# Graph network on one core: in the last four layers the operand of the next layer is scaled and split tile by tile at its eviction, into the other of two homes

## The diff under test

The operand gets two homes that take turns: `H` for LAYER2 and LAYER3B, and `LOW_HIGH` for LAYER3A and LAYER3C, whose high parts lie where `HN` was and whose low parts lie where `X` was. As soon as a tile's dense result is kept, the next step scales it by `DINV` and writes its high part (`next_high`, ScalarE) and its low part (`next_low`, VectorE) into the home that the running pass does not read; the loops over 26 tiles between the passes go. In LAYER2 each tile of `X` is written to device memory (`spill`) before its place is taken, and in LAYER3C it is read back tile by tile (`load_x`). `BIAS`, `GAIN` and `SHIFT` get a second buffer, and the parameters and weights of a pass are loaded in the last step of the pass before. In the first tile of a pass the transpose and the dense product of the last tile before it are put at other blocks. The core of the diff:

```diff
...
         FKEEP = at("FKEEP", [P, NP], F32, h_at + 12 * NP)
+        XL = at("XL", [P, T, F], F32, h_at)
+        away = (hn_at - base) // 4
+        LOW_HIGH = at("LOW_HIGH", [P, away + T * F], F32R, base)
...
         def cut_source(p):
-            return {LAYER1: HN, LAYER2: ACC, LAYER3A: R, LAYER3B: HN, LAYER3C: HN}[p]
+            return {LAYER1: HN, LAYER2: ACC}[p]
+        IN_OTHER = (LAYER3A, LAYER3C)
+        def high_part(p, j):
+            return LOW_HIGH[:, bass.ds(away + j * F, F)] if p in IN_OTHER else H[:, j, 0:F]
+        def low_part(p, j):
+            return LOW_HIGH[:, bass.ds(j * F, F)] if p in IN_OTHER else H[:, j, F + ONE:HC]
+        def both_parts(p, j):
+            if p in IN_OTHER:
+                return bass.AP(LOW_HIGH, j * F, [[away + T * F, P], [away, 2], [1, F]])
+            return bass.AP(H, j * HC, [[T * HC, P], [F + ONE, 2], [1, F]])
+        def kept(p, t):
+            return R[:, t, :] if p == LAYER2 else NB[:, :]
+        def bias_of(p):
+            return BIAS_1 if p == LAYER3A else BIAS
+        def gain_of(p):
+            return GAIN_1 if p == LAYER3B else GAIN
+        def shift_of(p):
+            return SHIFT_1 if p == LAYER3B else SHIFT
...
             LAYER1: [],
-            LAYER2: [weight(w1), spread(BIAS, b1)],
-            LAYER3A: [weight(w2), spread(BIAS, b2), spread(GAIN, g1), spread(SHIFT, be1)],
-            LAYER3B: [weight(w3), spread(BIAS, b3), spread(GAIN, g2), spread(SHIFT, be2)],
+            LAYER2: [weight(w1), spread(BIAS, b1), spread(GAIN, g1), spread(SHIFT, be1)],
+            LAYER3A: [weight(w2), spread(BIAS_1, b2)],
+            LAYER3B: [weight(w3), spread(BIAS, b3), spread(GAIN_1, g2), spread(SHIFT_1, be2)],
             LAYER3C: [spread(GAIN, g3), spread(SHIFT, be3)],
         }
+        cuts_of = {LAYER0: 4, LAYER1: 4, LAYER2: 5, LAYER3A: 6, LAYER3B: 7}
...
             sp.wait_ge(dense_done, T * LAYER2)
-            for p in (LAYER2, LAYER3A, LAYER3B, LAYER3C):
+            for p in (LAYER2, LAYER3A, LAYER3B):
                 load_all(p, adjb)
+            def load_x(k):
+                if beyond(k.u):
+                    sp.wait_ge(out_ready, k.t - 1)
+                sp.dma_start(XL[:, k.t, :], adjf[k.t, :, 0:F]).then_inc(xl_in[k.s], 16)
+            load(LAYER3C, Tile(0, 0), adjb)
+            load(LAYER3C, Tile(0, 1), adjb)
+            sp.wait_ge(lo_used, PRIME + 2 * T * LAYER3C)
+            load(LAYER3C, Tile(1, 0), adjb)
+            load_x(Tile(0, 0))
+            load(LAYER3C, Tile(1, 1), adjb)
+            load_x(Tile(0, 1))
+            with sp.Fori(2, T // 2) as u:
+                for s in range(2):
+                    load(LAYER3C, Tile(u, s), adjb)
+                    load_x(Tile(u - 1, s))
+            load_x(LAST.prev())
+            load_x(LAST)
...
                     act.wait_ge(dense_kept, T * (p - 1) + j + 1)
-                if p in L3:
-                    nc.scalar.activation(hi_of(j), src[:, j, :], ACT.Copy, scale=DINV[:, j:j + 1]).then_inc(split_hi, 1)
-                else:
-                    nc.scalar.activation(hi_of(j), src[:, j, :], ACT.Copy).then_inc(split_hi, 1)
+                nc.scalar.activation(hi_of(j), src[:, j, :], ACT.Copy).then_inc(split_hi, 1)
+            def spill(p, k):
+                if p == LAYER2:
+                    act.wait_ge(row_ready, T * p + k.t + 1)
+                    act.wait_ge(split_lo, T * (p + 1) + k.t)
+                    act.dma_start(adjf[k.t, :, 0:F], X[:, k.t, :]).then_inc(x_out, 16)
+            def next_high(p, k):
+                act.wait_ge(dense_kept, T * p + k.t + 1)
+                nc.scalar.activation(high_part(p + 1, k.t), kept(p, k.t), ACT.Copy,
+                                     scale=column(DINV, k.t)).then_inc(split_hi, 1)
...
                     act.wait_ge(w_lo, 2)
+                elif p in L3:
+                    act.wait_ge(w_lo, cuts_of[p - 1])
+                    act.wait_ge(nst_ready, T)
+                    act.wait_ge(row_ready, T * (p - 1))
+                    act.wait_ge(dense_kept, T * (p - 1))
                 else:
...
                     act.wait_ge(par_in, par_count(p))
+                    if p in L3:
+                        act.wait_ge(dense_done, T * p)
                     whole, high = (W, WHI) if p == LAYER0 else (WONE, WONE_CUT[0])
...
                         return
+                    if p in L3 and not old:
+                        cross(p - 1, LAST)
+                        if p == LAYER3A:
+                            row(p - 1, LAST)
+                        next_high(p - 1, LAST.prev())
+                        hi(p, k.next(), 0)
+                        if p != LAYER3A:
+                            row(p - 1, LAST)
+                        turned(p - 1, LAST)
+                        spill(p - 1, LAST)
+                        next_high(p - 1, LAST)
+                        hi(p, k.next(), 1)
+                        return
                     if old:
                         cross(p, k.prev())
+                    if p in L3 and isinstance(k.t, int) and k.t == 1:
+                        weights_hi(p)
+                    if p in AFTER and p != LAYER3C and beyond(k.t - 1):
+                        next_high(p, k.prev().prev())
                     if new:
                         hi(p, k.next(), 0)
+                    elif p != LAYER3C:
+                        hi(p + 1, first, 0)
                     if p == LAYER0 and k.s == 1 and beyond(k.u):
...
                         turned(p, k.prev())
+                        spill(p, k.prev())
                     if new:
                         hi(p, k.next(), 1)
+                    elif p != LAYER3C:
+                        hi(p + 1, first, 1)
+                        params(p + 1)
                     if old:
...
                             dense_1(p, Tile(k.u - 1, 0))
-                    elif p in L3:
-                        weights_hi(p)
                 tiles(act, step)
-                if p <= LAYER1:
-                    continue
-                after = p + 1 if p + 1 in OVERLAP else None
-                if after:
-                    hi(after, first, 0)
-                    cut_some(after, 0, HB - 3)
-                cross(p, LAST)
-                if after:
-                    cut_some(after, HB - 3, HB)
-                    hi(after, first, 1)
-                    cut_some(after, HB, HB + 6)
-                row(p, LAST)
-                if after:
-                    cut_some(after, HB + 6, T - 4)
-                turned(p, LAST)
-                dense_1(p, LAST)
-                if after:
-                    cut_some(after, T - 4, T)
-                    params(after)
+            cross(LAYER3C, LAST)
+            dense_1(LAYER3C, LAST)
             act.wait_ge(out_done, 16 * T)
...
                 dve.wait_ge(z_ready, m + 1)
-                nc.vector.tensor_tensor(SUM2[:, :], SUM2[:, :], GAIN[:, :], ALU.mult).then_inc(zg_ready, 1)
+                nc.vector.tensor_tensor(SUM2[:, :], SUM2[:, :], gain_of(p)[:, :], ALU.mult).then_inc(zg_ready, 1)
                 dve.wait_ge(zg_ready, m + 1)
...
                         dve.wait_ge(row_kept, m)
-                    nc.vector.tensor_tensor(ROW[:, :], SUM2[:, :], SHIFT[:, :], ALU.add).then_inc(row_ready, 1)
+                    nc.vector.tensor_tensor(ROW[:, :], SUM2[:, :], shift_of(p)[:, :], ALU.add).then_inc(row_ready, 1)
                 else:
-                    nc.vector.tensor_tensor(SUM2[:, :], SUM2[:, :], SHIFT[:, :], ALU.add).then_inc(row_ready, 1)
+                    nc.vector.tensor_tensor(SUM2[:, :], SUM2[:, :], shift_of(p)[:, :], ALU.add).then_inc(row_ready, 1)
                     dve.wait_ge(row_ready, n + 1)
-                    nc.vector.tensor_tensor(X[:, k.t, :], SUM2[:, :], X[:, k.t, :], ALU.add).then_inc(out_ready, 1)
+                    dve.wait_ge(xl_in[k.s], 16 * (k.u + 1))
+                    nc.vector.tensor_tensor(XL[:, k.t, :], SUM2[:, :], XL[:, k.t, :], ALU.add).then_inc(out_ready, 1)
...
+                    dve.wait_ge(split_lo, T * (p + 1) + k.t)
                     dve.wait_ge(dense_done, T * p + k.t + 1)
-                    nc.vector.tensor_tensor(HN[:, k.t, :], pd[:, 0:F], BIAS[:, :], ALU.add).then_inc(dense_kept, 1)
+                    nc.vector.tensor_tensor(kept(p, k.t), pd[:, 0:F], bias_of(p)[:, :], ALU.add).then_inc(dense_kept, 1)
...
                 dve.wait_ge(split_hi, cuts_before(p) + j + 1)
-                if p in L3:
-                    nc.vector.scalar_tensor_tensor(out=lo_of(j), in0=src[:, j, :], scalar=DINV[:, j:j + 1],
-                                                   in1=hi_of(j).bitcast(F32), op0=ALU.mult,
-                                                   op1=ALU.subtract).then_inc(split_lo, 1)
-                else:
-                    nc.vector.tensor_tensor(lo_of(j), src[:, j, :], hi_of(j).bitcast(F32), ALU.subtract).then_inc(
-                        split_lo, 1)
```

(77 more changed lines are left out.)

## The computation

```python
# layer 2
h = jnp.maximum(_layernorm(x, axis=-1), 0.0)
node = h @ W1; hw = jnp.einsum('nc,kcf->nkf', h, W2)
x = x + jax.nn.relu(adj @ jnp.einsum('nk,nkf->nf', node, hw) + node @ b)
# layer 3
h = jnp.maximum(_layernorm(x, axis=-1), 0.0)
dinv = jnp.sum(adj, axis=-1) ** (-0.5)
A = adj * dinv[:, None] * dinv[None, :]
h1 = h @ W1 + b1
n1 = _layernorm(jax.nn.relu(A @ h1) + h1, g1, be1)
h2 = n1 @ W2 + b2
n2 = _layernorm(jax.nn.relu(A @ h2) + n1, g2, be2)
h3 = n2 @ W3 + b3
n3 = _layernorm(jax.nn.relu(A @ h3) + n2, g3, be3)
x = x + n3
```

## Where the time went without the edit

| | before |
|---|---|
| median of 3 runs | 2309.32 us |
| profiled execution | 2308.76 us |
| its span | 2306.9 us |
| TensorE busy (PE) | 2256.2 us, 98% |
| VectorE busy (DVE) | 1705.6 us, 74% |
| ScalarE busy (ACT) | 867.1 us, 38% |
| share of TensorE in the chain that ended last | 91% |
| share of VectorE in it | 3% |
| moved by DMA | 285.36 MB, mean 124 GB/s |

### One profiled run, no edit

The page is one execution under the profiler, slowest core; times in us unless marked ns, Lnnn a source line. Parts: engine busy times, 40 slices in busy tenths (PEclk is TensorE's granted clock), DMA queues, the critical chain, the costliest instruction groups (busy, mean ns, idle before and its releaser), DMA issues.

```text
span 2306.9 us, 42370 instructions
## 1 busy us (share of the span) xinstructions
PE 2256.2 (98%) x13827; PEld 1989.8 (86%) x13827; DVE 1705.6 (74%) x3397; ACT 867.1 (38%) x1147; POOL 373.4 (16%) x336
## 2 busy tenths in 40 slices
PE   8999999999999999999999999999999999989998
PEld 6899998999988888888888888878887888878887
DVE  6887878888876666666676666577777777778887
ACT  5444447777720000000013444444444444443332
POOL 5000002434300000000001222112221121212222
PEclk9999999999999999999999999999999999999999
DMA  3444443554310000001103444445553555536663
GB/s 136 143 150 147 156 152 116 167 177 162 119 44 19 19 10 19 10 19 33 45 0 134 167 158 162 149 148 175 171 168 134 171 167 172 166 128 206 205 206 120
DMA packets 55564, 285.36 MB, mean 124 GB/s; under 512 B 6432, under 2 KB 13120, under 8 KB 55360
## 3 DMA queue, kind: packets, MB, share of 16 engines
q1 hardware_dynamic: 49088, 278.62, 36.7%
q10 hardware_dynamic: 6400, 5.90, 0.8%
HBM read 281.08 MB, written 3.41 MB: 123 GB/s over the span
## 4 chain that ended last, share of the span: by engine, by line
PE 91%; DVE 3%; issue 1%; ACT 1%; DMA 0%; POOL 0%; ACTq 0%; POOLq 0%; DVEq 0%
PE bank L1315 30%; PE bank L1347 26%; PE bank L1354 20%; PE bank L1342 7%; PE bank L1343 7%; PE bank L1398 1%; DVE H L996 1%; DVE LO L874 1%; PE bank L1601 0%; DMA SHIFT<-in_be 0%; PE bank L1374 0%; POOL RSTD L495 0%; ACT H L621 0%; DVE RAW L866 0%; ACTq L637 0%
## 5 line engine op out<-in xcount | busy, mean ns | idle before, releaser
L1347 PE MATMUL bank<-H,HI 128*128 128x512 f32 x2704 | 676.1, 399 | 17.2 <-DVE H L996 12.1
L1347 PEld LDWEIGHTS bank<-H,HI 128*128 128x128 f32 x2704 | 496.5, 189 | 127.1 <-issue 16.6
L1354 PE MATMUL bank<-H,LO 128*128 128x256 f32 (+1 forms) x4056 | 545.8, 285 | 0.8 <-DVE LO L874 0.8
L1354 PEld LDWEIGHTS bank<-H,LO 128*128 128x128 f32 x4056 | 514.8, 189 | 14.4 <-DVE LO L874 1.5
L1315 PE MATMUL bank<-EHI,H 128*128 128x512 f32 x1664 | 521.7, 394 | 0.3 <-DVE ELO L1166 0.3
L495 POOL TENSOR_TENSOR RSTD<-VE,HALF 128x1 f32 (+1 forms) x130 | 236.6, 1820 | 1735.9 <-DVE VE L920 1735.9
L1176 DVE SCALAR_TENSOR_TENSOR ACC<-bank,NODE,ACC 128x256 f32<-128x256 f32 x806 | 352.2, 479 | 179.8 <-PE bank L1315 165.1
L1315 PEld LDWEIGHTS bank<-EHI,H 128*128 128x128 f32 x1664 | 312.6, 188 | 74.5 <-DVE ACC L1176 0.6
L527 ACT ACTIVATE HI<-RAW 128x1664 fp32r<-128x1664 f32 x156 | 248.5, 1594 | 256.8 <-PE bank L1347 167.2
L1342 PE MATMUL bank<-H,HI 128*128 128x258 f32 (+1 forms) x1326 | 327.3, 287 | 1.8 <-DVE H L1046 1.3
L1315 PE MATMUL bank<-ELO,H 128*128 128x512 f32 x832 | 327.6, 394 | 0.0
(11 more groups left out here) (171 smaller groups left out, 2161.1 us busy)
## 6 DMA issues: line engine op xcount, KB each, us to landing
RAW<-in_adjb SPq DMA_DIRECT2D x156, 832.0 KB, 4.5
RAWX<-in_adjb SPq DMA_DIRECT2D x52, 832.0 KB, 4.5
RAWY<-in_adjb SPq DMA_DIRECT2D x52, 832.0 KB, 4.6
RAWZ<-in_adjb SPq DMA_DIRECT2D x52, 832.0 KB, 4.5
EW<-in_e_w SPq DMA_DIRECT2D x16, 512.0 KB, 3.5
out<-X ACTq DMA_DIRECT2D x26, 128.0 KB, 2.2
X<-in_x SPq DMA_DIRECT2D x1, 2560.0 KB, 11.3
WONE<-in_w ACTq DMA_DIRECT2D x3, 256.0 KB, 4.7
```

The lines of the kernel that those rows point to most:

```text
L1347: mm = nc.tensor.matmul(pacc[s][:, :], lhs, both, start=begin, stop=end and j == HB - 1)
L1354: mm = nc.tensor.matmul(pacc[s][:, 0:w], LO[:, q, j * P:(j + 1) * P], H[:, q * HB + j, 0:w], start=False, stop=False, skip_group_check=True)
```

## On the chip

Change in run time: -1.5%.

The changed kernel takes 2274.68 us (median of 4 runs, 2273.47 to 2275.19) against 2309.94 us (4 runs, 2305.57 to 2311.09): a ratio of 0.985, 95% interval 0.9834 to 0.9865, or 35.3 us less. The profiled execution took 2275.19 us.

What follows compares the result with a forecast made beforehand. TensorE was taken to bound the last four passes, losing time only at hand-overs; 2309.3 - 34 for the hand-overs + 5 for the added VectorE instruction gave about 2280 us, range 2267 to 2299.

Steps and rivals of the forecast that it cites:

- the hand-overs between the passes: At the three changes of pass from LAYER2 to LAYER3C: TensorE loses about 41 us, of which 34 us would be gained.
- The loads: Loads of weights at the hand-overs: the change takes them out of these places; no size of their own was given.
- What remains at each change of pass: The last tile's chain: 1 us left at the first hand-over, 2 to 4 at each of the others, 7 in all.
- The charge of 5 us for the operation added to every tile: LAYER2, 3A and 3B: one 0.48 us VectorE instruction per tile, nearly free, charged 0.1 us for 50 tiles.
- Nobody waits for the transfers of X: Store and load of X: the transfers are small and nobody waits for them; nothing was charged.
- The way to the slower side: Added instruction overruns the idle time, delaying 75 dense products by 1 us: 75 us, near 2350 us; chance of slower 0.07.

## Afterwards

### Why the prediction was right, and which terms were off

**The main cause, as forecast: the hand-overs between the passes.** The forecast was that TensorE lost 41 us at the three changes of pass, that about 7 would remain, and that 34 us would be gained. Measured between the same tiles the three stretches fell from 44.1, 45.7 and 32.0 us to 33.7, 32.4 and 21.0, together 34.7 us; the whole kernel fell from 2309.9 to 2274.7. The reason also held in its core: with 26 VectorE operations of the split's form, whose results nobody reads, put back at two of the three changes, and the operand still split ahead of time, these two grew by 9.7 and 8.5 us and the kernel took 2294.4 us. What counted was less that TensorE found no operand than that the last tile's sum, norm, transpose and dense product queued behind the splitting of the other tiles. ScalarE's copies put back alone cost 5.9 and 5.8 us; both together cost 8.9 and 8.8, so the two run side by side. With both put back the two stretches were still 4.4 and 2.2 us shorter than before the change. By the starts of the tiles in the traces, TensorE stood about 3 us at each of them, before the change, until the first block of the operand was written, and 1.6 us more at the first of the two lies in the second tile of the new pass; neither was tried alone.

**The loads: their share hangs on where the weights are split.** The forecast counted the loads of weights among what cost time there. The trace of before shows them at work: VectorE split the weights ahead of the sum that the second tile of LAYER3B needed, that split waited for the load, and TensorE stood 1.79 us for the ROW that came of it, the row that is transposed (chain of waits, before: start us, us, what; then the wait of TensorE, timeline, before):

```profile
1791.93 4.73 DMA SHIFT<-in_be
1796.69 0.64 ACT WHI L643
1797.35 0.30 DVE WHI L1015
...
1797.96 0.43 DVE SUM L901
```

```profile
1803.84 0.44 PE L1398 MATMUL bank<-IDN,ROW 128*128 128x128 f32 x2 [1.79 <-DVE ROW L948]
```

The second tiles of LAYER3A and LAYER3B took 12.69 and 12.55 us before the change and 10.93 and 10.94 after it. Yet with the loads put back to their old place in the changed kernel nothing was lost (2273.7 us): the change also moved the weights' split behind the LO of that tile, where a load that lands late is hardly missed. The old place of the split was not tried alone.

**What remains at each change of pass: 3.0, 2.2 and 0.9 us** by the passes' own pace, against forecasts of 1, 2 to 4 and 2 to 4. The sum, 6.1, met the estimate of 7 by errors that cancel, which is luck. The first was high in the profiled execution because the last tile's low part waited for X to be stored; in the six kernels of the experiments the same three tiles took 31.6 to 32.0 us, which leaves about 1 us, as forecast. The third was estimated too high.

**The charge of 5 us for the operation added to every tile: the term that was off.** VectorE writes the next operand's low part in one operation of 0.48 us a tile. The forecast let it fill the 0.53 us for which VectorE stood idle in each tile, waiting for RSTD (GpSimd's reciprocal standard deviation), and charged 0.1 us a tile, since LAYER3B's pace showed little slack. Measured: LAYER3A +0.6 us and LAYER3B -1.2 us over 23 tiles each. Slower matmuls from the second home (last section) are enough for LAYER3A's 0.6 us. The idle time was not a gap to be filled; it was RSTD held up by LO, VectorE's long operation on two SBUF inputs. RSTD took 2.1 us or more where it began just after LO and 0.55 us where it began just before. The trace of before has both cases in LAYER2, first the one tile where RSTD is ahead, then the next (timeline: start us, us, what):

```profile
1246.01 0.55 POOL L495 TENSOR_TENSOR RSTD<-VE,HALF 128x1 f32<-128x1 f32 x1 [8.64 <-DVE VE L920]
...
1246.10 1.89 DVE L874 TENSOR_TENSOR LO<-RAW,HI 128x1664 fp32r<-128x1664 f32 x1
```

```profile
1256.61 1.89 DVE L874 TENSOR_TENSOR LO<-RAWZ,HI 128x1664 fp32r<-128x1664 f32 x1
1256.67 2.23 POOL L495 TENSOR_TENSOR RSTD<-VE,HALF 128x1 f32 x1 [10.11 <-DVE VE L920]
```

The operation put ahead of LO keeps LO back by 0.4 us, RSTD slips in (0.60 us in LAYER3A), and the idle 0.53 us is gone, so the scaling that follows starts 0.1 us earlier although VectorE does one operation more. With the operation moved behind LO, RSTD took 2.13 us again, that 0.1 us was lost, and LAYER3B took 233.1 us instead of 232.0, as before the change. The Trainium skill, SBUF — State Buffer, section "Who interferes with whom", counts a VectorE instruction with two SBUF inputs and a GpSimd instruction that reads SBUF among those that contend, and says: "Issue order, not op shape, decides who blocks." These four RSTD times agree with it; LO is 1.89 us long in both cases above, so that RSTD held LO up in its turn is not seen.

The forecast was right that LAYER3B has little slack. HTLO, the low part of the transposed tile, comes there so close to TensorE's need of it that a tenth of a microsecond counts: TensorE's weight loads waited for it 1.7 us in all before and not at all after. The order of the two operations is not the only thing that moves this tenth. In the two kernels with extra VectorE work at the changes of pass LAYER3B took 233.6 and 233.7 us, with RSTD still at 0.60 us; why VectorE's chain is late there is not known. So the 1.2 us goes with HTLO's time, and only in part surely with RSTD.

**"Nobody waits for the transfers of X"** was wrong in the letter: VectorE waited 22 times for the store, 26.1 us in all, since a store took 6.0 us to land (median) where the output's, of the same size, took 2.4. It cost TensorE at most some 2 us: LAYER2's pace stayed at 10.56 us a tile; with the store issued earlier VectorE's wait vanished and the kernel took 2275.1 us, no less.

**The way to the slower side**, each dense product delayed by 1 us, did not open: after the change TensorE's matmuls waited for HTLO twice, 0.3 us in all.

The forecast of 2280 us was 5.3 us too high. In the profiled executions the time fell by 33.5 us where 34 - 5 = 29 was forecast: the charge was not due (LAYER3A and LAYER3B together took 0.6 us less, not 5 more), the hand-overs gave 0.7 us more, and LAYER3C took 1.6 us more, which was not forecast (last section). The other 1.8 us of the 35.3 by which the medians differ is of the size of the runs' spread.

### What to carry to other kernels

Where one pass hands over to the next, follow the last tile's chain and ask what else its engines must do before they come to it: 26 VectorE operations of 0.4 us each cost 9.7 and 8.5 us there, while one such operation in every tile in the middle of a pass cost nothing that could be measured. A gap in an engine's row that ends with another engine's short operation is to be explained before it is counted as room: an operation that takes 2.1 us in one place and 0.55 us in another was held up here, and which of two operations began first, by less than a tenth of a microsecond, decided it. A total that comes out near the forecast does not show that its terms did.

### What the runs showed of the hardware

The matmuls ran slightly slower from the second home. Half a tile of LAYER3C takes 4.58 us after and took 4.53 to 4.56 before; chain of waits, after:

```profile
2055.42 3.03 PE bank L1429 x13
2058.45 1.55 PE bank L1440 x13
2060.00 3.03 PE bank L1429 x13
2063.03 1.55 PE bank L1440 x13
```

and before, where the operand lay in `H`:

```profile
2099.72 3.01 PE bank L1347 x13
2102.73 1.55 PE bank L1354 x13
2104.28 3.00 PE bank L1347 x13
2107.28 1.53 PE bank L1354 x13
```

LAYER3A, in the second home, also shows 3.03 us in both halves, and LAYER3B, which stays in `H`, 3.02 and 3.00. Over LAYER3C this is the 1.6 us by which its stretch grew, 234.7 to 236.3 us, and it is enough for the 0.6 us by which LAYER3A's 23 tiles grew. It goes with the home in these three passes. The loads of X, which are new in LAYER3C, are not needed for it, as LAYER3A has none. Whether it is the distance between high and low part or their address was not tried.

TensorE's granted clock was lower at the hand-overs that stalled and not at those that didn't. In the kernel before the granted clock was 0.83 of full speed in the ten microseconds from 1775 and from 1785; in the changed kernel it was 1.00 in all eight ten-microsecond stretches that were read at the three hand-overs, where no single wait of TensorE was longer than 1.6 us. In the kernel with 26 extra VectorE operations at the hand-over it was 0.75 and 0.74 around TensorE's wait of 7.78 us there, and behind that wait five 512-column matmuls took 2.48 us that take 1.40 us in the changed kernel: a part of what this stall cost was paid after it, at the lower of the two levels, 1.2 GHz.
